# Gate and v of two rows in eight 64x32 tiles of TensorE, one row of a pair in the upper and one in the lower tiles

## The edit

Two rows of `x` are handled as a pair. `turn_x` turns blocks of 32 columns (24 transposes for a pair, four column tiles side by side), so that the first row of the pair lies in partitions 0 to 63 of `xt` and the second in 64 to 127, with high and low part one after the other. `gate_of` and `project` then use weights of 64x32 in eight tiles, one row of the pair in the upper four and one in the lower four, in three terms (high by high, high by low, low by high; low by low is no longer formed). `average` and `output` keep their matmuls. The two rows write to two banks of PSUM; gate and v now have a pair of banks each, `turn_x` shares the gate's and `output` the v's. ScalarE takes both rows' sigmoid in one instruction, and v in two instructions for a pair where there were three. The steps of all engines go by pairs in a new order. Raw `x` is held in four buffers, so that the final sum takes it from there and the second load of `x` is gone; GpSimd's order changes with it. The diff, cut to its core:

```diff
-PERIOD = 2 * R
-FIRST = 16
-LEAD_X = 6
-V_ODD = 3
-V_EVEN = 2
+PAIRS = R // 2
+PERIOD = 2 * PAIRS
+FIRST = PERIOD
+LEAD = 2
 AFTER = 2
+RAW = 4
...
+        xr = [reg[:, i * 1536:(i + 1) * 1536].rearrange("p (r c) -> p r c", c=C)
+              for reg, i in ((reg_x, 0), (reg_x, 1), (reg_z, 2), (reg_z, 3))]
+        xw = reg_z[:, 0:3072].rearrange("p (b r c) -> p b r c", b=2, c=C)
...
+        xt = reg_a[:, 0:3072].bitcast(F16).rearrange("p (q l n) -> p q l n", q=PERIOD, l=2)
...
+        gate = reg_g[:, 0:3072].rearrange("p (q s a n) -> p q s a n", q=2, s=2, a=2)
+        gt = reg_g[:, 3072:6144].bitcast(F16).rearrange("p (s l a n) -> p s l a n", s=4, l=2, a=2)
...
-        ps_vx, ps_g, ps_p = bank[4:6], bank[6], bank[7]
-        ps_xt = bank[5].bitcast(F16)
-        ps_lg, ps_back, ps_w = bank[4], bank[5], bank[6:8]
+        ps_g = pair[2][:, :].rearrange("p (s n) -> p s n", s=2)
+        ps_v = pair[3][:, :].rearrange("p (s n) -> p s n", s=2)
+        ps_xt = bank[4].bitcast(F16)
+        ps_lg, ps_back = bank[4], bank[5]
+        ps_gn = bank[7]
...
+            def step(it, q):
+
+                def sigmoid(g, a):
+                    wait(act, g_pe, it, 2 * PERIOD, 2 * g + a + 1)
+                    if a == 0:
+                        wait(act, gated_sb, it, 2 * PERIOD, 2 * g - 2)
+                    act.activation(gate[:, g % 2, :, a, :], ps_g[:, :, 0:N], ACT.Sigmoid, scale=wback[:, 1:2])\
+                       .then_inc(g_sb, 1)
+
+                def v_hi(k, part):
+                    wait(act, v_pe, it, 2 * PERIOD, 2 * k + part + 1)
+                    if part == 0:
+                        wait(act, o_pe, it, 2 * PERIOD, 2 * k - 2 * R + 2)
+                    else:
+                        wait(act, p_pe, it, PERIOD, k - 2)
+                    act.activation(v_rows(vh, k, part), ps_v[:, :, 0:D * (2 - part)], ACT.Copy).then_inc(vh_sb, 1)
+
...
+                if exists(it, q, -1):
+                    gated_hi(2 * q - 1)
+                if exists(it, q, 1):
+                    v_hi(q + 1, 1)
+                m = ln_group(it, q, {1: 2, 2: 5}, 3)
+                if m:
+                    wait(act, ln_normed, it, 2, m + 1)
+                    wait(act, x_pe, it, PERIOD, PAIRS * (m - 1))
+                    store_hi(m)
+                if exists(it, q, LEAD):
+                    k = q + LEAD
+                    wait(act, x_pe, it, PERIOD, k + 1)
+                    act.activation(xt[:, k % PERIOD, :, :].rearrange("p l n -> p (l n)"), ps_xt[:, 0:2 * N], ACT.Copy)\
+                       .then_inc(xt_sb, 1)
+                    v_hi(k, 0)
+                if exists(it, q, 0):
+                    gated_hi(2 * q)
+                if exists(it, q, 1):
+                    sigmoid(q + 1, 0)
+                m = ln_group(it, q, {1: 0, 2: 3}, 6)
                 if m:
                     wait(act, ln_centred, it, 2, m + 1)
                     square(m)
+                if exists(it, q, 1):
+                    sigmoid(q + 1, 1)
...
+            def step(it, q):
+
+                def v_lo(k, part):
+                    wait(dve, vh_sb, it, 2 * PERIOD, 2 * k + part + 1)
+                    dve.tensor_tensor(v_rows(vl, k, part), ps_v[:, :, 0:D * (2 - part)], v_rows(vh, k, part),
+                                      op=ALU.subtract).then_inc(vl_sb, 1)
+
+                def gated(c):
+                    wait(dve, o_pe, it, 2 * PERIOD, c + 1)
+                    wait(dve, g_sb, it, 2 * PERIOD, 2 * (c // 2) + 2)
+                    dve.scalar_tensor_tensor(ps_o[c % 2], ps_o[c % 2], 1.0 / W_SCALE, gate[:, c // 2 % 2, c % 2, :, :],
                                              ALU.mult, ALU.mult).then_inc(gated_sb, 1)
+
+                def gated_lo(c):
+                    wait(dve, ghi_sb, it, 2 * PERIOD, c + 1)
+                    dve.tensor_tensor(gt[:, c % 4, 1, :, :], ps_o[c % 2], gt[:, c % 4, 0, :, :],
+                                      op=ALU.subtract).then_inc(glo_sb, 1)
+
+                if exists(it, q, -1):
+                    gated_lo(2 * q - 1)
+                if exists(it, q, 1):
+                    v_lo(q + 1, 1)
+                if exists(it, q, -2):
+                    k = q - 2
+                    n = k // PAIRS
+                    wait(dve, p_pe, it, PERIOD, k + 1)
+                    wait(dve, res_ready, it, 2, n + 1)
+                    o = ob[:, n % 2, 2 * (k % PAIRS):2 * (k % PAIRS) + 2, :, :].rearrange("p s t c -> p s (t c)")
+                    dve.scalar_tensor_tensor(o, ps_v[:, :, D:D + T * C], oscale[:, 0:1], o,
+                                             ALU.mult, ALU.add).then_inc(fin_sb, 1)
+                if exists(it, q, 0):
+                    gated(2 * q)
+                if exists(it, q, LEAD):
+                    v_lo(q + LEAD, 0)
+                if exists(it, q, 0):
+                    gated_lo(2 * q)
+                    gated(2 * q + 1)
...
+            HALVES = (slice(0, C), slice(C, 2 * C))
+            TERMS = ((0, wvg_hi), (0, wvg_lo), (1, wvg_hi))
...
+                def turn_x(k):
+                    m = k // PAIRS
+                    if k % PAIRS == 0:
+                        pe.wait_ge(xlo_done, m + 1)
+                    if k > 1:
+                        pe.wait_ge(g_sb, 2 * k - 2)
+                    elif k:
+                        pe.wait_ge(xt_sb, k)
+                    for l in range(2):
+                        for t in range(T):
+                            u = l * T + t
+                            for j in range(4):
+                                last = nc.tensor.transpose(
+                                    ps_xt[32 * j:32 * j + 32, u * P:(u + 1) * P],
+                                    xs[:, m % 2, 2 * (k % PAIRS) + j // 2, t, l * C + j % 2 * 32:l * C + j % 2 * 32 + 32],
+                                    ident_h[:, :])
+                    last.then_inc(x_pe, 1)
...
+                def project(k, part):
+                    if part == 0:
+                        pe.wait_ge(xt_sb, k + 1)
+                        if k > 3:
+                            pe.wait_ge(fin_sb, k - 3)
+                    if 2 * k + part > 0:
+                        pe.wait_ge(vl_sb, 2 * k + part)
+                    for t in range(T - 1) if part == 0 else (T - 1,):
+                        for n, (l, w) in enumerate(TERMS):
+                            for j, (r, rows) in itertools.product(range(4), enumerate(HALVES)):
+                                last = mm(ps_v[32 * j:32 * j + 32, r, t % 2 * D:(t % 2 + 1) * D],
+                                          xt[rows, k % PERIOD, l, t * P + 32 * j:t * P + 32 * j + 32], w[rows, 0:D],
+                                          start=n == 0, stop=n == 2)
+                    last.then_inc(v_pe, 1)
...
+                def gate_of(g, a):
+                    if g + a:
+                        pe.wait_ge(g_sb, 2 * g + a)
+                    for n, (l, w) in enumerate(TERMS):
+                        for j, (r, rows) in itertools.product(range(4), enumerate(HALVES)):
                             cols = slice(D + a * P + 32 * j, D + a * P + 32 * j + 32)
-                            last = mm(ps_g[32 * j:32 * j + 32, 0:N], w[:, cols], xt[:, s % PERIOD, :],
-                                      start=l == 0, stop=l == 1)
+                            last = mm(ps_g[32 * j:32 * j + 32, r, 0:N], w[rows, cols], xt[rows, g % PERIOD, l, :],
+                                      start=n == 0, stop=n == 2)
                     last.then_inc(g_pe, 1)
...
+                def output(n):
+                    pe.wait_ge(glo_sb, 2 * n + 2)
+                    if n:
+                        pe.wait_ge(fin_sb, n)
+                    for r in range(2):
+                        for t in range(T):
+                            o = ps_v[:, r, D + t * C:D + (t + 1) * C]
+                            for a in range(2):
+                                g_hi, g_lo = (gt[:, (2 * n + r) % 4, l, a, t * P:(t + 1) * P] for l in range(2))
+                                mm(o, g_hi, wo_hi[:, a, :], start=a == 0, stop=False)
+                                mm(o, g_hi, wo_lo[:, a, :], start=False, stop=False)
+                                last = mm(o, g_lo, wo_hi[:, a, :], start=False, stop=a == 1)
                     last.then_inc(p_pe, 1)
...
+                here, ahead, beyond = 0 <= q < NP, 0 <= q + 1 < NP, q + LEAD < NP
+                if here:
+                    if q == 0:
+                        pe.wait_ge(wl_sb, 2 * T * T)
+                    if q:
+                        pe.wait_ge(glo_sb, 2 * q - 1)
+                    pe.wait_ge(vh_sb, 2 * q + 2)
+                    pe.wait_ge(vl_sb, 2 * q + 2)
+                    average(2 * q, 0)
+                if beyond:
+                    turn_x(q + LEAD)
+                if here:
+                    average(2 * q, 1)
+                if beyond:
+                    if q == -LEAD:
+                        pe.wait_ge(wl_sb, 2 * T * (T - 1) + 2)
```

(200 more changed lines are left out.)

108 lines of the change are left out of this document (21 added, 87 removed).

## What the kernel has to compute

```python
zn = layer_norm(z, gamma_z, beta_z)
logits = einsum('bqkz,zh->bhqk', zn, w_z) + b_z[None, :, None, None]
logits = logits + (INF * (mask - 1.0))[:, None, :, :]
w = softmax(logits, axis=-1)
mn = layer_norm(_gn(x), gamma_m, beta_m)
v = (mn @ w_v + b_v).reshape(B, S, N, H, C)
o = einsum('bhqk,bskhc->bsqhc', w, v)
g = sigmoid(mn @ w_g + b_g).reshape(B, S, N, H, C)
out = x + (o * g).reshape(B, S, N, H * C) @ w_o + b_o
```

## Baseline

| what | value |
|---|---|
| median of 3 runs (lowest, highest) | 3023.32 us (3019.52, 3023.83) |
| the profiled execution's own time | 3021.64 us |
| its span | 3019.8 us |
| TensorE matmul (PE) busy | 2879.1 us, 95% |
| TensorE weight load (PEld) busy | 2077.4 us, 69% |
| VectorE (DVE) busy | 2230.7 us, 74% |
| ScalarE (ACT) busy | 1948.7 us, 65% |
| GpSimd (POOL) busy | 1734.7 us, 57% |
| chain that ended last: PE / DVE / issue | 86% / 7% / 4% |

### Its profile

The page is one execution under the profiler, slowest core; times in us unless marked ns, Lnnn a source line. Parts: engine busy times, 40 slices in busy tenths (PEclk is TensorE's granted clock), DMA queues, the critical chain, the costliest instruction groups (busy, mean ns, idle before and its releaser), DMA issues.

```text
span 3019.8 us, 157947 instructions
## 1 busy us (share of the span) xinstructions
PE 2879.1 (95%) x70202; PEld 2077.4 (69%) x70202; DVE 2230.7 (74%) x3341; ACT 1948.7 (65%) x3192; POOL 1734.7 (57%) x624
## 2 busy tenths in 40 slices
PE   7787669999999999999999999999999999999999
PEld 4555447777777777777777777777777777777776
DVE  7999976777777677777677777776777777777775
ACT  5666556666666666666666666666666666666665
POOL 4877665556555555656555565555556555555650
PEclk9998879999999999999999999999999999999999
DMA  8988612211222221122222112222211222221111
GB/s 360 389 349 335 268 44 66 66 55 45 65 66 66 66 66 56 46 65 66 66 66 66 55 49 62 66 66 66 66 58 48 61 66 66 66 66 56 51 57 38
DMA packets 213569, 286.78 MB, mean 95 GB/s; under 512 B 5366, under 2 KB 202104, under 8 KB 202248
## 3 DMA queue, kind: packets, MB, share of 16 engines
q1 hardware_dynamic: 211776, 276.84, 27.0%
q0 software_dynamic: 192, 0.59, 0.1%
q10 hardware_dynamic: 1032, 0.21, 0.0%
HBM read 227.29 MB, written 50.33 MB: 92 GB/s over the span
## 4 chain that ended last, share of the span: by engine, by line
PE 86%; DVE 7%; issue 4%; POOL 1%; DMA 1%; ACT 0%; ACTq 0%; DVEq 0%; POOLq 0%; SPq 0%
PE pair L1040 51%; PE pair L1071 11%; PE pair L1056 11%; PE pair L1095 4%; DVE reg_o L812 4%; PE pair L1097 3%; PE pair L1096 3%; PE pair L1083 3%; DVE reg_a L829 1%; DVE reg_g L777 1%; DMA reg_z<-in_L_conv_z 0%; POOL ln_rstd L488 0%; PE pair L977 0%; POOL reg_g L306 0%; POOL reg_x L490 0%
## 5 line engine op out<-in xcount | busy, mean ns | idle before, releaser
L1040 PE MATMUL pair<-wth,reg_v 128*32 128x384 f16 x24576 | 1686.9, 327 | 4.2 <-issue 3.8
L628 ACT ACTIVATE reg_g<-pair,wback 128x384 f32<-128x384 f32 x1024 | 594.4, 580 | 832.3 <-PE pair L1056 832.1
L1040 PE MATMUL pair<-reg_w,reg_v 128*32 128x384 f16 x12288 | 1048.9, 326 | 1.8 <-issue 1.8
L901 DVE TENSOR_TENSOR reg_v<-pair,reg_v 128x512 f16<-128x512 f32 x768 | 530.6, 691 | 538.8 <-ACT reg_v L636 535.5
L1040 PEld LDWEIGHTS pair<-wth,reg_v 128*32 128x32 f16 x24576 | 673.1, 97 | 316.7 <-issue 9.4
L936 DVE TENSOR_TENSOR reg_g<-pair,reg_g 128x768 f16<-128x768 f32 x512 | 488.6, 954 | 126.8 <-ACT reg_g L660 121.7
L483 POOL TENSOR_TENSOR reg_x<-reg_x,ln_mean 128x1536 f32<-128x1536 f32 x64 | 176.9, 2764 | 669.5 <-DVE ln_mean L856 669.5
L912 DVE SCALAR_TENSOR_TENSOR pair<-pair,reg_g 128x768 f32<-128x768 f32 x512 | 494.9, 967 | 82.0 <-PE pair L1040 72.4
L636 ACT ACTIVATE reg_v<-pair 128x512 f16<-128x512 f32 x768 | 454.0, 591 | 1.6 <-PE pair L1071 1.6
L660 ACT ACTIVATE reg_g<-pair 128x768 f16<-128x768 f32 x512 | 415.7, 812 | 55.3 <-DVE pair L912 53.1
L1040 PEld LDWEIGHTS pair<-reg_w,reg_v 128*32 128x32 f16 x12288 | 339.6, 97 | 117.4 <-issue 4.0
(11 more groups left out here) (136 smaller groups left out, 4111.4 us busy)
## 6 DMA issues: line engine op xcount, KB each, us to landing
reg_v<-in_x SPq DMA_DIRECT2D x12, 4096.0 KB, 12.7
reg_x<-in_x SPq DMA_DIRECT2D x64, 768.0 KB, 5.3
reg_o<-in_x SPq DMA_DIRECT2D x64, 768.0 KB, 4.8
out<-reg_o SPq DMA_DIRECT2D x64, 768.0 KB, 7.3
reg_x<-in_L_conv_z SPq DMA_DIRECT2D x36, 1024.0 KB, 11.6
reg_z<-in_L_conv_z SPq DMA_DIRECT2D x36, 1024.0 KB, 12.0
mk<-in_L_conv_mask POOLq DMA_DIRECT2D x3, 192.0 KB, 2.9
reg_w<-in_L_conv_w_v ACTq DMA_DIRECT2D x1, 64.0 KB
```

The costliest lines, as they stand in the source:

```text
L628: act.activation(gate[:, s % 2, a, :], ps_g[:, 0:N], ACT.Sigmoid, scale=wback[:, 1:2]).then_inc(g_sb, 1)
L901: dve.tensor_tensor(vl[at].rearrange("p u n -> p (u n)"), ps_vx[i % 2][:, :], vh[at].rearrange("p u n -> p (u n)"), op=ALU.subtract).then_ ...
L1040: last = mm(ps_o[c % 2][32 * j:32 * j + 32, a, :], v[:, b, T * s + k, h * HC:(h + 1) * HC], w[:, k, h, :], start=k == 0 and n == 0, stop=k ...
```

## A guess before measuring

TensorE's instruction stream was taken as the bound: per pair, 0.66 us saved in gate and v less 0.33 us for shape changes, over 256 pairs 85 us. Forecast 2940 us, range 2850 to 3090.

## On the chip

| | before | after |
|---|---|---|
| median (lowest, highest), us | 3023.32 (3019.52, 3023.83) | 3065.2 (3058.99, 3067.08) |
| span of the profiled execution, us | 3019.8 | 3063.3 |
| instructions in the profile | 157,947 | 183,992 |

What follows compares the result with a forecast made beforehand.

Steps and rivals of the forecast that it cites:

- TensorE's stream sets the end, other engines have slack: Steady window: TensorE's instruction stream bounds the kernel, busy 1072 of 1080 us at full clock; DVE has 71%, ACT 66%.
- Eight tiles run side by side: Gate and v: 2x3 and 3x3 passes of eight tiles at once take 1.97 us a pair instead of 2.63.
- The narrow transposes cost what the wide ones did: Transposes of a pair: the 24 narrow ones should take the same 0.34 us as the six wide ones.
- A change of tile shape costs about 0.10 us: TensorE, between passes of different tile shape: five changes a pair instead of two, 0.33 us more.
- Net 0.33 us a pair, 85 us: Per pair of rows: 0.66 us saved in gate and v, less 0.33 us for shape changes; 85 us in all.
- The new order brings few new waits: Order of work: DVE and ACT get several microseconds between a result and its use, so few new waits; no size given.
- The strongest way to a slower kernel: Gate, v and transposes: a 27 ns floor between instructions adds 1.31 us a pair, about 3360 us; slower overall 0.26.
- The removed load and GpSimd's order lie off the path: Second load of x and GpSimd's order: neither lies on the path that sets the end; no size given.

## Afterwards

### Why the prediction was wrong

It forecast 2940 us, a gain, with a range of 2850 to 3090 us and a chance of 0.26 for slower. The measured time of 3065.2 us lies in the range, on the other side.

The main cause of the outcome: TensorE runs out of instructions. Its program is written out in full and comes from memory in blocks of 16 KB. While the load and the store of `x` for a group of eight rows occupy the DMA engines, the next block waits: around 1500 us two blocks start 7.4 us apart, where 3.8 us is the median. Before, TensorE takes 532 instructions for a pair of rows in 10.07 us, 53 in a microsecond, and what it has at hand carries it over with 11 us of idle time of this kind in all. The changed stream takes 648 in 9.78 us, 66 in a microsecond, and runs dry at 52 of its 64 groups of eight rows, for 91 us of idle time in all. All 55 gaps of over 0.3 us ended 1.2 to 1.6 us after a block had landed. With the transfers cut to one row of eight the same instructions took 2925.43 us; with the load only moved away from the store they took 2993.21 us; and the kernel before with nearly as many instructions in a pair (322 matmuls with their weight loads, by cutting columns into more matmuls), its tile shape, order and transfers untouched, took 3125.4 us.

Point by point:

- *TensorE's stream sets the end, other engines have slack.* Right. With the transfers cut, PE was busy 1297.75 of the 1298 us from 1602 to 2900 us, and in the changed kernel TensorE's waits for other engines from 440 to 3040 us come to 0.3 us.
- *Eight tiles run side by side: 1.97 us for gate and v of a pair instead of 2.63.* Right. Eight matmuls of v start 0.11 us after the eight before them, eight of the gate 0.16 us.
- *The narrow transposes cost what the wide ones did.* Right, 0.34 us.
- *A change of tile shape costs about 0.10 us, and there are three more of them in a pair.* Right: 0.11 us. The Trainium skill states, in "TensorEngine Tiling (Array Packing)", section Tiling Modes, that changing the tiling mode drains the engine, and the extra 0.11 us ahead of the first matmul of a new shape fits that.
- *Net 0.33 us a pair, 85 us.* Right in its mechanism and nearly in size: 0.29 us, 74 us.
- *The new order brings few new waits.* Right for waits on semaphores. The step that failed stands here: the sum was closed with nothing entered for the supply of instructions. Each further matmul brings its weight load, so a pair needs 22% more instructions in less time, and that eats up what bridges a transfer. What stood there in its place is 91 us of idle time, and with what follows on it 140 us in all: the same stream took 2925.43 us with the transfers cut and 3065.2 us with them. The profile before had a sign of it: 18 gaps of 0.3 to 1.3 us in TensorE's second stage, all but one put down to "issue".
- *The strongest way to a slower kernel: a floor of 27 ns between matmuls, 3360 us.* The side was right and the mechanism wrong. Starts of v's matmuls follow each other at 14 ns on average (eight in 0.11 us), and with the transfers cut nothing of a floor is left. The Trainium skill, "TensorE: Matmul & The Clock Gate", Part 1, gives about 25 ns below which starts never come; between matmuls that go to different tiles this trace mostly has 2 to 5 ns, so for them the measurement decides.
- *The removed load and GpSimd's order lie off the path.* Right for GpSimd. For the transfers it looked at their data alone, which nobody waits for; through the fetch of instructions, where the load starts relative to the store is worth 72 us here.

The Trainium skill describes the fetch in "Runtime: NRT & Kernel Launch", section Instruction fetch mechanics: blocks of 16 KiB, a FIFO of 2048 instructions for TensorE, and a cost of crossing a block that is mostly hidden. The blocks agree with the records of the queue that brings instructions (16 KB each). The depth does not show here: by an estimate from the page's figure, 2048 instructions would last 31 us at 66 in a microsecond, and TensorE stood still 4.7 to 7.1 us, mostly some 400 instructions, after the last block had landed. Nor is the cost hidden, with 91 us of idle time; here the measurements decide.

What is not shown: whether the block waits behind the transfers in the DMA engines' own order or for another reason that comes with them, and why eleven of the 28 gaps of 1.77 us or more were followed by a stretch at 1.2 GHz and the others not. Those stretches are a smaller part of the loss: the eleven pairs of rows with one took 18 us more than the median and their gaps explain.

### What to carry to other kernels

For a program that is written out in full, count TensorE's instructions per microsecond beside its columns. Packing more, smaller tiles wins array time and raises that count, and the bill comes where bulk transfers hold up the fetch. Look in the profile for idle time put down to "issue" in the middle of equal instructions, and for the distance of the blocks on the instruction queue. If they stand together with the transfers, split the transfers and move them apart before giving up the denser stream: that alone turned a loss of 1.4% into a gain of 1.0% here.

### What the runs showed of the hardware

- TensorE's reserve of instructions is small. A distance of 7.4 us between two blocks of 16 KB cost 2.4 us of standstill at 66 instructions in a microsecond, and from 440 to 2950 us all 19 blocks that landed over 7 us after the one before came with a gap. At 53 instructions in a microsecond, in the kernel before, 21 of 32 such blocks passed without a gap of over 0.3 us, and the other eleven had one of 0.3 to 0.8 us.
- With the two transfers of 768 KB apart, the 60 longest distances between blocks were 5.5 us on average, 1.7 above the median; in the stretch around 1500 us, two transfers in a row held a block back by 3.6 us (7.4 instead of 3.8).
- The eight 64x32 tiles take 64x256 and 64x384 matmuls with their weight loads at the pace of four 128x32 tiles (0.11 and 0.16 us), so twice as many per time, with upper and lower tiles writing to two banks.
- In the changed kernel, eleven of the 28 standstills of 1.77 us or more were followed within 2 us by a stretch at 1.2 GHz, and none of the shorter ones was; the second stage of the kernel before, with no standstill over 1.3 us until its last microseconds, had no such stretch until then.
